# Four engine-wide meetings removed, the next batch's layer norm placed in the output projection, part of the dt chain placed on GpSimd

**Profiler page.** How to read it: one execution, slowest core, us unless ns; L and a number is a source line. 1 busy time by engine, 2 the same in 40 slices (tenths; PEclk the granted TensorE clock), 3 DMA queues, 4 the chain that set the end, 5 groups by cost and what they waited for, 6 DMA issues and landing times.

```text
span 2891.3 us, 42591 instructions
## 1 busy us (share of the span) xinstructions
PE 2705.3 (94%) x15406; PEld 2154.7 (75%) x15406; DVE 1977.0 (68%) x3046; ACT 1465.6 (51%) x2996; POOL 1412.5 (49%) x1020
## 2 busy tenths in 40 slices
PE   6899999999989899988978999999999898999888
PEld 4688888888878577657856888888888685776577
DVE  5799999999972441363467999999999624414534
ACT  5455556555545332373365555555555453324633
POOL 2366666666640233354423766666666403343543
PEclk9899999999999899999989999999999898999999
DMA  3344444444425223205523444444444252221064
GB/s 99 109 160 143 146 152 154 146 155 150 143 95 143 76 80 82 61 1 171 167 66 127 150 157 144 143 150 159 143 152 156 87 142 72 80 81 52 12 189 131
DMA packets 163504, 348.96 MB, mean 121 GB/s; under 512 B 19809, under 2 KB 21601, under 8 KB 162657
## 3 DMA queue, kind: packets, MB, share of 16 engines
q1 hardware_dynamic: 156096, 334.57, 36.5%
q10 hardware_dynamic: 7200, 11.68, 1.2%
HBM read 343.15 MB, written 3.01 MB: 120 GB/s over the span
## 4 chain that ended last, share of the span: by engine, by line
PE 77%; DVE 13%; ACT 4%; issue 2%; POOL 2%; DMA 1%; ACTq 0%; DVEq 0%; SPq 0%; POOLq 0%
PE ps L334 14%; PE ps L336 14%; PE ps L335 14%; PE ps L948 4%; PE ps L970 4%; PE ps L971 4%; PE ps L972 4%; PE ps L1347 3%; PE ps L936 3%; PE ps L1348 3%; PE ps L953 3%; PE ps L924 2%; DVE ps L1138 2%; DVE s_tok L1192 1%; POOL Pm L1960 1%
## 5 line engine op out<-in xcount | busy, mean ns | idle before, releaser
L413 POOL TENSOR_TENSOR w_lo<-raw,w_hi 128x512 fp32r<-128x512 f32 x576 | 843.2, 1472 | 750.9 <-ACT w_hi L406 750.6
L406 ACT ACTIVATE w_hi<-raw 128x512 fp32r<-128x512 f32 (+1 forms) x660 | 413.4, 628 | 556.8 <-PE ps L336 280.4
L334 PE MATMUL ps<-xl,w_hi 128*128 128x512 f32 x1472 | 602.9, 410 | 40.5 <-POOL w_lo L413 25.6
L335 PE MATMUL ps<-xh,w_lo 128*128 128x512 f32 x1472 | 582.5, 396 | 0.0
L336 PE MATMUL ps<-xh,w_hi 128*128 128x512 f32 x1472 | 582.5, 396 | 0.0
L1138 DVE TENSOR_TENSOR_SCAN ps<-eL,ident 128x512 f32<-128x512 f32 x256 | 460.7, 1800 | 0.5
L1051 ACT ACTIVATE Xd<-Xk,to_end 128x64 f32<-128x64 f32 x768 | 222.2, 338 | 355.2 <-DVE Xk L1130 355.2
L334 PEld LDWEIGHTS ps<-xl,w_hi 128*128 128x128 f32 x1472 | 282.5, 192 | 106.7 <-issue 36.7
L1250 POOL TENSOR_TENSOR yacc<-yacc,ysq 128x512 f32<-128x512 f32 x112 | 144.6, 1291 | 435.6 <-ACT ysq L1069 435.6
L336 PEld LDWEIGHTS ps<-xh,w_hi 128*128 128x128 f32 x1472 | 281.3, 191 | 60.8
L335 PEld LDWEIGHTS ps<-xh,w_lo 128*128 128x128 f32 x1472 | 282.8, 192 | 57.4 <-issue 3.4
(11 more groups left out here) (233 smaller groups left out, 4920.3 us busy)
## 6 DMA issues: line engine op xcount, KB each, us to landing
raw<-in_wf SPq DMA_DIRECT2D x576, 256.0 KB, 4.2
eL<-step_decay SPq DMA_DIRECT2D x128, 512.0 KB, 4.2
eC<-chunk_decay SPq DMA_DIRECT2D x128, 384.0 KB, 4.7
raw<-in_wi SPq DMA_DIRECT2D x168, 256.0 KB, 2.7
q_scale<-in_q_scales SPq DMA_DIRECT2D x84, 256.0 KB, 3.5
xt<-in_x ACTq DMA_DIRECT2D x3, 1024.0 KB, 7.9
fx<-in_x ACTq DMA_DIRECT2D x2, 1024.0 KB, 5.3
out_x<-xo ACTq DMA_DIRECT2D x8, 256.0 KB, 2.5
```

The lines of the kernel that those rows point to most:

```text
L334: pe.matmul(out, hi, xlo, start=first, stop=False)
L335: pe.matmul(out, lo, xhi, start=False, stop=False)
L406: act.activation(m.w_hi[:, n % RING, :], src, ACT.Copy).then_inc(s.hi_ready, 1)
L413: pool.tensor_tensor(m.w_lo[:, n % RING, :], src, m.w_hi[:, n % RING, :].bitcast(F32), ALU.subtract).then_inc(s.lo_ready, 1)
```

**Timings so far.**

| | PE | DVE | ACT | POOL |
|---|---|---|---|---|
| busy, us, of the span | 2705.3 | 1977.0 | 1465.6 | 1412.5 |
| busy, 1460 to 1480 us | 13.48 | 10.68 | 5.96 | 3.08 |
| busy, 1480 to 1500 us | 17.64 | 13.29 | 19.25 | 6.52 |
| busy, 1500 to 1520 us | 16.71 | 17.70 | 14.82 | 7.62 |
| busy, 1520 to 1540 us | 15.81 | 15.41 | 11.20 | 3.83 |

**Task.**

```python
def _layernorm(x, axis=-1, eps=1e-05):
    m = jnp.mean(x, axis=axis, keepdims=True)
    v = jnp.var(x, axis=axis, keepdims=True)
    return (x - m) / jnp.sqrt(v + eps)

proj = hidden_states @ in_proj_w.T
gate, hBC, dt = jnp.split(proj, [INTER, INTER + CONV_DIM], axis=-1)
# hBC = silu(causal conv of 4 taps), split into hs, B, C
A = -jnp.exp(A_log)
dt = jax.nn.softplus(dt + dt_bias)
A_dt = A * dt
A_cs = jnp.cumsum(A_dt, axis=-1)          # within chunks of 128 tokens
Lmat = jnp.exp(segsum(A_dt))
Y_diag = jnp.einsum('bclsh,bcshp->bclhp', Gm * Lmat, X)
# ... states between chunks, gate, group norm, out projection

# layer 1: attention, then w_o
out = out.transpose(0, 2, 1, 3).reshape(B, S, LATENT)
return out @ w_o.T

# int4 weights of layer 1's feed-forward network
W = q.reshape(O, In // g, g) * s[:, :, None]
```

**Patch.** The four `meet` calls per batch are gone. The memory regions are laid out anew, and the places that the meetings protected have waits on single semaphores. The next batch's x is loaded in the middle of the attention, straight into `xn`; its mean is taken ahead of the output projection, its variance between the second and the third block of the projection, and its normalised parts are formed there and at the end of feed-forward 1. The int4 scales are loaded once q is final, their first three tiles are scaled behind the attention, and the stores of a batch's output are issued within the next batch's B/C stage. Of the 19 VectorE operations of the dt chain 13 go to GpSimd, between its low parts. The first six tiles of the scan are loaded ahead of the decay stores. The diff, cut to its core:

```diff
             low_part(dve, m, s, b, part, k - 1)
 
 
-def ln0_pe(pe, m, s, b):
+def mean0(pe, m, s, b):
     pe.wait_ge(s.x_loaded, (b + 1) * 16)
-    pe.wait_ge(s.ff_hh, b * 2 * MF + 1)
     for k in range(KX):
-        mm = pe.matmul(m.ps[:, LN_MEAN, :], m.mean_w[:, :], m.xt[:, k, :], start=k == 0, stop=k == KX - 1)
+        mm = pe.matmul(m.ps[:, LN_MEAN, :], m.mean_w[:, :], m.xn[:, k, :], start=k == 0, stop=k == KX - 1)
     mm.then_inc(s.ln_mm, 1)
+
+
+def variance0(pe, m, s, b):
     for k in range(KX):
         variance(pe, m, s, b, 0, k)
-    meet(pe, s, b, IN_LN0)
-
-
-def ln0_act(act, m, s, b):
+
+
+def squares0(act, m, s, b):
     for k in range(KX):
         square(act, m, s, b, 0, k)
-    act.wait_ge(s.stored, b * KX * 16 + 1)
-    deviation(act, m, s, b, 0)
-    meet(act, s, b, IN_LN0)
-    bc_prepare(act, m, s)
-    for k in range(KX):
-        high_part(act, m, s, b, 0, k)
-
-
-def ln0_dve(dve, m, s, b):
-    dve.wait_ge(s.x_loaded, (b + 1) * 16)
+
+
+def centre0(dve, m, s, b):
     dve.wait_ge(s.ln_mm, b * 4 + 1)
     for k in range(KX):
-        centre(dve, m, s, b, 0, m.xt, k)
-    meet(dve, s, b, IN_LN0)
+        centre(dve, m, s, b, 0, m.xn, k)
+
+
+def normalise0(dve, m, s, b):
+
     inverse_deviation(dve, m, s, b, 0)
-    normalise(dve, m, s, b, 0)
+    dve.wait_ge(s.ln_rs, b * 2 + 1)
+    for k in range(KX):
+        dve.wait_ge(s.ln_sq, b * 2 * KX + (k + 1))
+        dve.tensor_tensor(m.xn[:, k, :], m.xn[:, k, :], m.rstd[:, :], ALU.mult).then_inc(s.ln_xn, 1)
 
 
 def ln1_pe(pe, m, s, b):
@@ -537,14 +524,12 @@
         pe.wait_ge(s.fo_x, b * 2 * KX + (k + 1))
         mm = pe.matmul(m.ps[:, LN1_MEAN, :], m.mean_w[:, :], m.sT[:, k, :], start=k == 0, stop=k == KX - 1)
     mm.then_inc(s.ln_mm, 1)
-    meet(pe, s, b, IN_LN1)
 
 
 def ln1_act(act, m, s, b):
     for k in range(KX):
         square(act, m, s, b, 1, k)
         high_part(act, m, s, b, 1, k)
-    meet(act, s, b, IN_LN1)
     deviation(act, m, s, b, 1)
     att_prepare(act, m, s)
 
@@ -556,7 +541,6 @@
             centre(dve, m, s, b, 1, m.sT, k)
         if k:
             low_part(dve, m, s, b, 1, k - 1)
-    meet(dve, s, b, IN_LN1)
     inverse_deviation(dve, m, s, b, 1)
 
 
...
-N_DT = 19
+N_DT = 6
+N_DT_POOL = 13
 N_DT_ACT = 9
-FIRST = N_BC + 2
+FIRST = N_BC + RAW
...
-def bc_prepare(act, m, s):
+def bc_prepare(act, m, s, b):
+
+    act.dma_start(m.xn[:, :, :], m.A["x"][b]).then_inc(s.x_loaded, 16)
     for dst, name in ((m.dtw[:, :, :], "dtw"), (m.dtb[:, :], "dtb"), (m.alog[:, :], "alog"), (m.bcp[:, :, :], "bcp"),
                       (m.jp[:, :, :], "jp")):
         act.dma_start(dst, m.A[name]).then_inc(s.bc_loaded, 16)
...
+    if g == 0 and b:
+        pe.wait_ge(s.fo_g, b * 2 * KX)
     if g >= 2:
...
-            act.wait_ge(s.dt_dve, done + 3)
+            act.wait_ge(s.dt_pool, b * N_DT_POOL + 1)
             act.activation(lw, w, ACT.Ln).then_inc(s.dt_act, 1)
...
-            act.wait_ge(s.dt_dve, (b + 1) * N_DT)
+            act.wait_ge(s.dt_pool, (b + 1) * N_DT_POOL)
...
     for i in range(N_BC + 1):
+        if b and 1 <= i <= KX:
+            store(act, m, s, b - 1, i - 1)
+        if i == G:
+            act.wait_ge(s.stored, b * KX * 16 + 1)
         if i < N_BC:
...
+        if i == 6:
+            dve.wait_ge(s.dt_pool, pooled + 5)
+            dve.scalar_tensor_tensor(dt, z, 0.0, sp2, ALU.max, ALU.add).then_inc(s.dt_dve, 1)
             dve.wait_ge(s.dt_dve, done + 3)
-            dve.tensor_scalar(d, w, 1.0, None, ALU.subtract).then_inc(s.dt_dve, 1)
-        if i == 4:
-            dve.wait_ge(s.dt_dve, done + 4)
-            dve.tensor_tensor(e, u, d, ALU.subtract).then_inc(s.dt_dve, 1)
...
         if i == 9:
 
-            dve.wait_ge(s.dt_act, acted + 6)
-            dve.tensor_scalar(den, th, -1.0, 1.0, ALU.mult, ALU.add).then_inc(s.dt_dve, 1)
-            dve.tensor_scalar(num, th, 1.0, None, ALU.add).then_inc(s.dt_dve, 1)
-            dve.wait_ge(s.dt_dve, done + 11)
+            dve.wait_ge(s.dt_pool, pooled + 6)
             dve.reciprocal(rd, den).then_inc(s.dt_dve, 1)
...
-    for n in range(RING, N_BC + RING):
-        make_lo(pool, m, s, at, n)
+    acted = number(pool, b * N_DT_ACT)
...
+    def dt_step(i):
+
+        if i == 3:
+            pool.wait_ge(s.dt_act, acted + 2)
+            pool.tensor_scalar(w, u, 1.0, None, ALU.add).then_inc(s.dt_pool, 1)
+            pool.wait_ge(s.dt_pool, pooled + 1)
+            pool.tensor_scalar(d, w, 1.0, None, ALU.subtract).then_inc(s.dt_pool, 1)
+            pool.wait_ge(s.dt_pool, pooled + 2)
+            pool.tensor_tensor(e, u, d, ALU.subtract).then_inc(s.dt_pool, 1)
+        if i == 5:
+            pool.wait_ge(s.dt_pool, pooled + 3)
+            pool.wait_ge(s.dt_act, acted + 4)
+            pool.tensor_tensor(sp, e, rw, ALU.mult).then_inc(s.dt_pool, 1)
+            pool.wait_ge(s.dt_pool, pooled + 4)
+            pool.tensor_tensor(sp2, sp, lw, ALU.add).then_inc(s.dt_pool, 1)
+        if i == 8:
+
+            pool.wait_ge(s.dt_act, acted + 6)
+            pool.tensor_scalar(den, th, -1.0, 1.0, ALU.mult, ALU.add).then_inc(s.dt_pool, 1)
+            pool.tensor_scalar(num, th, 1.0, None, ALU.add).then_inc(s.dt_pool, 1)
+            pool.tensor_scalar(near, adt, -1.0, None, ALU.is_gt).then_inc(s.dt_pool, 1)
+        if i == 10:
+            pool.wait_ge(s.dt_pool, pooled + 8)
+            pool.wait_ge(s.dt_dve, done + 6)
+            pool.tensor_tensor(q, num, rd, ALU.mult).then_inc(s.dt_pool, 1)
+            pool.wait_ge(s.dt_pool, pooled + 9)
+            pool.tensor_tensor(q, q, ex, ALU.subtract).then_inc(s.dt_pool, 1)
+            pool.wait_ge(s.dt_pool, pooled + 10)
+            pool.tensor_tensor(q, q, near, ALU.mult).then_inc(s.dt_pool, 1)
+            pool.wait_ge(s.dt_pool, pooled + 11)
+            pool.tensor_tensor(eL, ex, q, ALU.add).then_inc(s.dt_pool, 1)
+            pool.wait_ge(s.dt_pool, pooled + 12)
+            pool.memset(eL.rearrange("p (c l) -> p c l", c=NC)[:, :, 0:1], 0.0).then_inc(s.dt_pool, 1)
+
+    for i in range(N_BC):
+        make_lo(pool, m, s, at, i + RING)
+        dt_step(i)
...
     def weights(o, n):
-        load_tile(sp, m, s, o.at, n, m.A["wf"][n])
+        if n >= FIRST:
+            load_tile(sp, m, s, o.at, n, m.A["wf"][n])
...
-        if o.first and i == 0:
-            weights(o, 18)
-            weights(o, 19)
-        elif o.last and i >= 7:
+        if o.last and i >= 7:
             if i < 9:
                 weights(o, o.w0 + (31 + i))
-        else:
+        elif not o.first or i:
             for n in range(3):
...
         if f >= 2:
             pe.wait_ge(s.ff_h, o.h + (f - 1))
+        elif kind == 1:
+            pe.wait_ge(s.s2_copied, b * KX + (f + 3))
+            if f == 1 and b + 1 < NB:
+                pe.wait_ge(s.ln_sd, (b + 1) * 2 + 1)
...
 def ffn_act(act, m, s, b, kind):
     if kind == 0:
-        act.dma_start(m.fs[:, :], m.A["fs"]).then_inc(s.fs_loaded, 16)
-        load_x(act, m, b, s.fx_loaded, m.fx)
-    start = Stage(act, b, kind)
-    if kind == 1:
-
-        load_x(act, m, number(act, NB - 1 - b), s.x_loaded, m.xt)
-        for k in range(RING):
-            make_hi(act, m, s, start.at, start.base + k)
-    if kind == 0:
-        act.wait_ge(s.fs_loaded, (b + 1) * 16)
+        act.wait_ge(s.m_ready, (b + 1) * TILES * 2 + 1)
+        act.dma_start(m.fx[:, :, :], m.A["x"][b]).then_inc(s.fx_loaded, 16)
...
     o = run_stages(act, b, kind, stage)
+    if kind == 1 and b + 1 < NB:
+        act.wait_ge(s.w_used, o.at.tiles + (o.base + N_FFN - 2 + RING))
+        nxt = At(act, b + 1)
+        for k in range(KX):
+            high_part(act, m, s, b + 1, 0, k)
+            if k < 2:
+                make_hi(act, m, s, nxt, k)
     act.wait_ge(s.w_used, o.at.tiles + (o.base + N_FFN + RING))
     for k in range(KX):
         act.activation(m.gg[:, k, :], m.ps[:, FDN + k, :], ACT.Silu,
                        scale=m.fs[:, 2 * MF + k:2 * MF + k + 1] if kind == 0 else 1.0).then_inc(s.fo_g, 1)
-    if kind == 1:
-        for k in range(KX):
-            act.wait_ge(s.fo_x, b * 2 * KX + KX + (k + 1))
-            act.dma_start(m.A["out"][bass.ds(b, 1), :, k, :].rearrange("o p t -> p (o t)"),
-                          m.xo[:, k, :]).then_inc(s.stored, 16)
+    if kind == 1 and b + 1 < NB:
+        make_hi(act, m, s, nxt, RING - 1)
+
+
+def store(act, m, s, b, k):
+
+    act.wait_ge(s.fo_x, b * 2 * KX + KX + (k + 1))
+    act.dma_start(m.A["out"][b, :, k, :], m.xo[:, k, :]).then_inc(s.stored, 16)
...
     dve.wait_ge(s.q_loaded[k % RAW], (at.q_rounds + (k // RAW + 1)) * 16)
-    dve.wait_ge(s.lo_ready, at.los + (lo_number(n - RING) + RAW + 1))
+    if k >= RING:
+        dve.wait_ge(s.lo_ready, at.los + (lo_number(n - RING) + RAW + 1))
...
     run_stages(dve, b, kind, stage)
+    if kind == 1 and b + 1 < NB:
+        for k in range(KX):
+            low_part(dve, m, s, b + 1, 0, k)
...
+    if b + 1 < NB:
+        pe.wait_ge(s.p_ready, first + N_UNITS)
+        mean0(pe, m, s, b + 1)
 ```

(132 more changed lines are left out.)

**Outcome.** Change in run time: -2.7%.

The changed kernel takes 2816.07 us (median of four runs, 2815.36 to 2816.66), against 2893.13 us for the kernel before in the same measurement. The ratio is 0.9734, with a 95% interval of 0.9717 to 0.975: 77 us less.

What follows compares the result with a forecast made beforehand. TensorE was taken to set the span (94% busy), but to stand idle behind serial chains where the change acts. The terms summed to -56 us, giving 2837 us, with 2815 to 2860 us for 8 in 10.

Steps and rivals of the forecast that it cites:

- Entry of feed-forward 1, forecast -22 us: Second feed-forward entry: loading scales during attention removes 8.9 us waits and about 2 us of low-clock matmuls per batch, -22 us.
- Batch boundary, forecast -14 us: Between batches: preparing operands beforehand removes the 21.5 us gap, while mean and variance still cost about 7 us, -14 us.
- Meetings in the second norm and behind the scan, forecast -8 and -2 us: Without meetings, the second layer norm gains some 4 us per batch, -8 us; after the scan perhaps 1 us each, -2 us.
- B/C stage, forecast -12 us: B/C stage: 4 us from 13 fewer VectorE operations and 2 us from early scan weights, in each batch, -12 us.
- First batch's start, forecast +2 us: Start of the first batch: more loads run beside that of x, costing +2 us.
- The strongest rival: B/C stages: GpSimd slows VectorE, stretching 48 taps each by 1.1 us; 106 us on top, 2943 us; chance of slower 0.04.

**Why the forecast time was too high by 21 us.**

The direction was right, and each part of the change did what it was argued to do, but the sum of -56 us was short of the measured -77 us. That 2816.07 us still lies in the range, 1.1 us above its lower edge, is partly luck.

The main cause of the outcome: TensorE no longer stands behind serial chains at four kinds of places, and runs fewer of the matmuls behind them at the low clock. It was idle for 186.0 us before and 131.8 us after, and the same 15406 matmul instructions kept it busy for 22.9 us less. Put back alone in the changed kernel, the int4 scale loads and first tiles at the entry of feed-forward 1 cost 22.9 us, the B/C stage's two edits together 22.3 us, the norm of batch 2 at the boundary 20.0 us, and the meetings behind the scan and in the second norm 13.5 us. They sum to 78.7 us, against the 77.1 us between the two medians. That agreement is closer than the measurement allows: each part is uncertain by some 4 us, and by the ratios to the kernel before the sum is 86.8 us.

- **Entry of feed-forward 1, forecast -22 us.** Right: 22.9 us. The chain was scale load, scaling, rounding, low part, with matmuls at 0.43 us instead of 0.23 behind it.
- **Batch boundary, forecast -14 us.** The mechanism was right, a gap of 21.5 us less the mean and the variance, which now run in the output projection. With the norm put back, the stretch behind feed-forward 1 was 22.7 us longer and the one ahead of it 5.5 us shorter, so the overlap is worth 17.2 us. The step "a gap of 21.5 us less 7" left out that in the old place the matmuls behind the gap ran at the low clock (0.77 and 0.43 us for the first ones), and charged 7 us where 5.5 were paid.
- **Meetings in the second norm and behind the scan, forecast -8 and -2 us.** 13.5 us by the times. The stretches that hold the norm's meeting alone were 4.6 and 5.8 us longer with it, 10.4 us in all. Behind the scan the drain made TensorE wait 0.8 us a batch. The sizes were right within the uncertainty. The forecast read the 4 us a batch from the first low part of x, but the variance needs only the squares, and with the meeting put back the first of these was ready 5.0 us before the variance began. TensorE waited 6.4 us for the drain where it waits 1.5 us without it.
- **B/C stage, forecast -12 us.** This is the term that was mis-sized, and about half of the miss: with both edits undone the kernel took 22.3 us more. It was put together as 4 us a batch from the dt chain on GpSimd and 2 us a batch from the early weight loads. The first was about right: alone it is worth 5.8 us by the times and 7.7 us by the stage lengths. The second was wrong by a factor of three: alone 11.8 us by the times and 12.9 us by the stage lengths. What the forecast left out is the low clock, which it had counted at the entry of feed-forward 1 only. With both edits undone, TensorE stood idle for only 10.5 us more in the two stages; for the other 12.5 us its matmuls took longer, with the low clock granted for 41.0 us of the two stages instead of 10.2. At the 0.4 us that a microsecond at the low clock cost in the scan stage (last section), the 30.8 us would be 12.3 us, an estimate that covers the 12.5. The wait itself was undersized too. ScalarE stood 5.87 us for the first late tile with the late loads put back alone (6.89 us in the kernel before), against 2.26 us at the same tile in the kernel after, and TensorE stood idle for 3.2 us more a batch.
- **First batch's start, forecast +2 us.** Wrong: the five loads that now go out behind the load of x cost nothing. TensorE waited 12.9 us for x before and 12.6 us after.
- **The strongest rival, that GpSimd's work would stretch each of VectorE's convolution taps by 1.1 us.** It did not come: the 48 taps of a B/C stage have a median of 0.749 us in both kernels. The 0.61 and 1.69 us of one VectorE operation, which the rival leaned on, belong to operations with both inputs in SBUF; the taps read one input from PSUM. The Trainium skill, "SBUF — State Buffer", section "Who interferes with whom", says so: a VectorE instruction with at most one SBUF input, outside the two-port modes, does not contend with GpSimd. By that rule the trace agrees.

The unchanged scan stage gives the single experiments an uncertainty of their own. From the first product of X with dt to the next first silu of a feed-forward output it took 820.7 to 827.9 us in the sixteen cases (eight kernels, two batches). The kernel after had 825.9 and 822.4, the kernel before 827.4 and 825.2, so 4.3 of the 77 us are of this kind, and the times of the single experiments hold up to 4 us of it. The lengths follow the time at the low clock (last section). Why that time differs from case to case stays open.

**What to carry to other kernels.**

The meetings of all engines were not dear by themselves here (0.8 us behind the scan); what they held back was. Look at what is issued only behind a meeting, a load above all, and count the whole chain from that issue to the first matmul, and the matmuls at the low clock behind it.

Do not price a wait of TensorE by its idle time alone. In the B/C stage more than half of what the two edits gave, 12.5 of 23.0 us, was matmuls that took longer, mostly at the low clock; before a change, read the granted clock of the stretch as well as its waits. When several queues end in the same stage, undo the edits singly and together: apart they gave 20.7 us here and together 23.0 us by the stage lengths.

Work moved to a slower engine can pay even where the operations take longer: the 13 operations of the first batch took 8.5 us on VectorE and 16.1 us on GpSimd, and the move was still worth 5.8 us over both batches. GpSimd had the idle time, and most of the results are needed only several steps later.

**What the runs showed of the hardware.**

**The scan stage was longer by the time at the low clock.** The sixteen cases, by the time for which TensorE had 1.2 GHz in the stage:

| low clock, us | cases | length of the stage, us |
|---|---|---|
| 7 | 1 | 820.7 |
| 10 | 3 | 822.4 to 822.6 |
| 14 | 1 | 824.5 |
| 17 | 5 | 825.2 to 826.8 |
| 20 | 4 | 825.5 to 825.9 |
| 24 | 2 | 827.4 to 827.9 |

A microsecond at the low clock thus cost about 0.4 us. Stretches of the kernel after that begin 729 us behind the start of the scan stage, in batch 1 and in batch 2, show it: 71 matmuls at a granted clock of 0.67 against 86 at 0.91.

```profile
840.00:860.00 20.00, 13.71 (x71) 11.00 (x70) 6.49 (x10) 6.98 (x11) 1.27 (x1) 0.67 0.17 45
2230.50:2250.50 20.00, 13.89 (x86) 11.34 (x86) 6.89 (x11) 8.53 (x14) 1.29 (x1) 0.91 0.27 82
```

**VectorE and GpSimd slow each other only with certain operands.** VectorE's operations on two SBUF tiles took 0.68 to 0.69 us alone and 1.63 to 1.76 us while GpSimd made low parts (0.61 and 1.69 in the rows of a chain, which end a piece where the next begins). Timeline of VectorE in the kernel after:

```profile
939.05 0.69 DVE L1472 TENSOR_TENSOR gt<-gg,sT 128x512 f32<-128x512 f32 x1
939.77 0.69 DVE L1474 TENSOR_TENSOR sT<-gt,fx 128x512 f32<-128x512 f32 x1
940.38 1.76 DVE L1472 TENSOR_TENSOR gt<-gg,sT 128x512 f32<-128x512 f32 x1
942.17 1.63 DVE L1474 TENSOR_TENSOR sT<-gt,fx 128x512 f32<-128x512 f32 x1
```

And of GpSimd at the same time:

```profile
939.94 4.99 POOL L400 TENSOR_TENSOR w_lo<-raw,w_hi 128x512 fp32r<-128x512 f32 x3 [92.85 <-ACT w_hi L393]
```

In the B/C stage the one dt operation left on VectorE that multiplies by a column went from 0.49 us before to 1.40 us after, within a run of GpSimd low parts, while the taps beside it kept 0.75 us. The order of the starts counts as well: in the same run a VectorE operation on two SBUF tiles that began 0.03 us ahead of a low part kept its 0.68 us, and the low part took 1.81 us instead of 1.3. GpSimd took 1.00 to 1.50 us for the operations that VectorE did mostly in 0.41 to 0.69 us.

**A change of activation table cost 1.28 us and nothing behind it.** In the chain of the kernel after the table load is followed at once by the next activation:

```profile
1439.55 1.28 ACT L750
1440.85 0.60 ACT BT L750
```

The Trainium skill, "ScalarE: Activation LUTs", section "What ACT_TABLE_LOAD costs", gives 1283 ns for the load, which the trace confirms, and a further drain of about 1380 ns, of which this chain shows nothing.
